# Layernorm of x1 in two halves in a decoder layer's first stage

### Which function is being tuned?

```python
def _L0_attn_ref(x, Wq, Wk, Wv, Wo, bo):
    q = softmax(x @ Wq, axis=-1)
    k = softmax(x @ Wk, axis=-2)
    v = x @ Wv
    ctx = einsum('bnd,bne->bde', k, v) * scale
    y = einsum('bnd,bde->bne', q, ctx) / D_OUT
    return y @ Wo + bo

x = _layernorm(x + _L0_attn_ref(x, ...))          # x1: 4 x 1024 x 512, float32
x = _layernorm(x + _L0_xattn_ref(x, ctx_512, ...)) # needs x1 @ Wq, Wk, Wcq, Wv and ctx_512 @ Wck, Wcv
x = _layernorm(x + _L0_ffn_ref(x, ...))            # experts
```

### What was edited?

The first four tiles are normalised between the y tiles five and six, and turned on TensorE ahead of the eighth y tile. The second four are normalised behind the eighth, and turned behind the third entry of the list of pieces (two strips' pieces and one of the context). Two pieces change places, so that both pieces ahead of the second turn use only the first 512 tokens. The variances and the power of minus a half are computed in two halves. The copies out of PSUM are cut in two in the same way.

```diff
--- before.py
+++ after.py
@@ -159,6 +159,7 @@
         w_split = [wk, wq, *w_heads, w_v, w_kc, w_vc]
         w_scale = [1.0, 1.0] + [WEIGHT] * 6
         EARLY = 2
+        X1_TURN, LATE_TURN = 7, 3
         XT_BANK = (0, 2, 4, 6, 1, 3, 5, 7)
         Q_ORDER = (4, 5, 6, 7, 0, 1, 2, 3)
 
@@ -180,6 +181,8 @@
             for c in range(C):
                 n = N if w < 3 else S
                 pieces += [(w * C + c, w, c, a, min(BANK, n - a)) for a in range(0, n, BANK)]
+
+        pieces[1], pieces[2] = pieces[2], pieces[1]
         for g in range(CG):
             pieces.insert(3 * g + 2, ("context", g))
         HP = len(pieces)
@@ -305,8 +308,10 @@
                 pool.wait_ge(x_split, b + 1)
                 pool.wait_ge(xbo_ready, b * NT + NT)
                 pool.dma_start(x[:, :, :], x_dram[next_row(b)]).then_inc(x_loaded, 16)
-                pool.wait_ge(var_ready, b * 2 + 2)
-                pool.tensor_tensor(rstd[:, :], var_eps[:, :], const.minus_half[:, :], ALU.pow).then_inc(rstd_ready, 1)
+                for half in (slice(0, NT // 2), slice(NT // 2, NT)):
+                    pool.wait_ge(var_ready, b * 4 + (2 if half.start == 0 else 4))
+                    pool.tensor_tensor(rstd[:, half], var_eps[:, half], const.minus_half[:, half], ALU.pow)\
+                        .then_inc(rstd_ready, 1)
                 pool.wait_ge(piece_psum, b * PIECES + (piece_of_ctx + 1))
                 load_ctx(pool, next_row(b))
                 pool.wait_ge(x1_stored, b * 16 + 16)
@@ -383,24 +388,32 @@
                         last = pe.transpose(ps[:, t, cols(c)], q_e[:, t, cols(c)], ident[:, :])
                     last.then_inc(qt_psum, 1)
 
-                for t in range(NT):
-                    pe.wait_ge(qt_ready, b * NT + (t + 1))
-                    product(pe, ps[:, t, :], lambda i, j: q_t[i][:, j, cols(t)], lambda i, j: m_mat[i][:, j, :], C)\
-                        .then_inc(y_psum, 1)
-
-                for t in range(NT):
+                def turn_x1(t):
                     pe.wait_ge(x1_ready, b * NT + (t + 1))
                     for c in range(C):
                         last = pe.transpose(ps[:, t, cols(c)], x1[:, t, cols(c)], ident[:, :])
                     last.then_inc(x1t_psum, 1)
 
+                for t in range(NT):
+                    if t == X1_TURN:
+                        for i in range(NT // 2):
+                            turn_x1(i)
+                    pe.wait_ge(qt_ready, b * NT + (t + 1))
+                    product(pe, ps[:, t, :], lambda i, j: q_t[i][:, j, cols(t)], lambda i, j: m_mat[i][:, j, :], C)\
+                        .then_inc(y_psum, 1)
+
                 pe.wait_ge(ctx_loaded, b * 32 + 32)
                 pe.wait_ge(w_ready, C + len(w_split))
                 for p, piece in enumerate(pieces):
+                    if p == LATE_TURN:
+                        for t in range(NT // 2, NT):
+                            turn_x1(t)
                     if p >= 8:
                         pe.wait_ge(piece_done, b * PIECES + (p - 7))
-                    elif p < 2:
-                        pe.wait_ge(x1t_ready, b * NT + (p + 1) * (NT // 2))
+                    elif p == 0:
+                        pe.wait_ge(x1t_ready, b * NT + NT // 2)
+                    elif p == LATE_TURN:
+                        pe.wait_ge(x1t_ready, b * NT + NT)
                     bank = ps[:, p % 8, :]
                     if piece[0] == "context":
                         g = piece[1]
@@ -435,15 +448,15 @@
 
             return part[:, t, :].rearrange("p (c n) -> p c n", c=C)
 
-        def high_copy(b, psum_sem, high_sem, dst, tile=feature_tile, banks=range(NT)):
-
-            for t in range(NT):
+        def high_copy(b, psum_sem, high_sem, dst, tile=feature_tile, banks=range(NT), some=range(NT)):
+
+            for t in some:
                 nc.scalar.wait_ge(psum_sem, b * NT + (t + 1))
                 nc.scalar.activation(tile(dst[0], t), bank_chunks(banks[t]), ACT.Copy).then_inc(high_sem, 1)
 
-        def low_copy(b, high_sem, ready_sem, dst, tile=feature_tile, banks=range(NT)):
-
-            for t in range(NT):
+        def low_copy(b, high_sem, ready_sem, dst, tile=feature_tile, banks=range(NT), some=range(NT)):
+
+            for t in some:
                 nc.vector.wait_ge(high_sem, b * NT + (t + 1))
                 nc.vector.tensor_tensor(tile(dst[1], t), bank_chunks(banks[t]), tile(dst[0], t), ALU.subtract)\
                     .then_inc(ready_sem, 1)
@@ -497,9 +510,11 @@
                     act.activation(m_mat[0][:, c, :], ps[:, C + c, :], ACT.Identity, scale=k_scale[:, c:c + 1])\
                         .then_inc(mh_ready, 1)
                 high_copy(b, qt_psum, qh_ready, q_t)
-                high_copy(b, x1t_psum, x1h_ready, x_t)
+                high_copy(b, x1t_psum, x1h_ready, x_t, some=range(NT // 2))
 
                 for p, piece in enumerate(pieces[:HP]):
+                    if p == LATE_TURN:
+                        high_copy(b, x1t_psum, x1h_ready, x_t, some=range(NT // 2, NT))
                     if piece[0] == "context":
                         act.wait_ge(piece_psum, b * PIECES + (p + 1))
                         src, cols = ctx_group(p, piece[1])
@@ -574,29 +589,52 @@
 
                 dve.wait_ge(qrec_ready, b * 2 + 2)
                 dve.wait_ge(xbo_ready, b * NT + NT)
+                def aggregate(t):
+                    dve.bn_aggr(mean_var[:, t, :], stats[:, t, :]).then_inc(mv_ready, 1)
+
+                def variance(half):
+
+                    last = half * 4 + 3
+                    dve.wait_ge(mv_ready, b * NT + last)
+                    dve.wait_ge(stats_ready, b * NT + last + 1)
+                    dve.tensor_scalar(var_eps[:, last - 3:last], mean_var[:, last - 3:last, 1], EPS, None, ALU.add)\
+                        .then_inc(var_ready, 1)
+                    aggregate(last)
+                    dve.wait_ge(mv_ready, b * NT + last + 1)
+                    dve.tensor_scalar(var_eps[:, last:last + 1], mean_var[:, last:last + 1, 1], EPS, None, ALU.add)\
+                        .then_inc(var_ready, 1)
+
+                def normalise(t):
+                    dve.wait_ge(rstd_ready, b * 2 + t // 4 + 1)
+                    dve.tensor_scalar(x1[:, t, :], x1[:, t, :], mean_var[:, t, 0:1], rstd[:, t:t + 1],
+                                      ALU.subtract, ALU.mult).then_inc(x1_ready, 1)
+
                 for t in range(NT):
                     dve.wait_ge(y_psum, b * NT + (t + 1))
                     if t:
                         dve.wait_ge(stats_ready, b * NT + t)
                     dve.scalar_tensor_tensor(out=x1[:, t, :], in0=ps[:, t, :], scalar=q_rec[:, t:t + 1],
                                              in1=x1[:, t, :], op0=ALU.mult, op1=ALU.add).then_inc(r_ready, 1)
-                    if t:
-                        dve.bn_aggr(mean_var[:, t - 1, :], stats[:, t - 1, :]).then_inc(mv_ready, 1)
+                    if t % 4:
+                        aggregate(t - 1)
                     dve.wait_ge(r_ready, b * NT + (t + 1))
                     dve.bn_stats(stats[:, t, :], x1[:, t, :]).then_inc(stats_ready, 1)
-                dve.wait_ge(mv_ready, b * NT + (NT - 1))
-                dve.wait_ge(stats_ready, b * NT + NT)
-                dve.tensor_scalar(var_eps[:, 0:NT - 1], mean_var[:, 0:NT - 1, 1], EPS, None, ALU.add).then_inc(var_ready, 1)
-                dve.bn_aggr(mean_var[:, NT - 1, :], stats[:, NT - 1, :]).then_inc(mv_ready, 1)
-                dve.wait_ge(mv_ready, b * NT + NT)
-                dve.tensor_scalar(var_eps[:, NT - 1:NT], mean_var[:, NT - 1:NT, 1], EPS, None, ALU.add).then_inc(var_ready, 1)
-                dve.wait_ge(rstd_ready, b + 1)
-                for t in range(NT):
-                    dve.tensor_scalar(x1[:, t, :], x1[:, t, :], mean_var[:, t, 0:1], rstd[:, t:t + 1],
-                                      ALU.subtract, ALU.mult).then_inc(x1_ready, 1)
-                low_copy(b, x1h_ready, x1t_ready, x_t)
+                    if t == 3:
+                        variance(0)
+                    if t in (4, 5):
+                        normalise(2 * (t - 4))
+                        normalise(2 * (t - 4) + 1)
+                    if t == X1_TURN - 1:
+                        low_copy(b, x1h_ready, x1t_ready, x_t, some=range(NT // 2))
+                variance(1)
+                if X1_TURN == NT:
+                    low_copy(b, x1h_ready, x1t_ready, x_t, some=range(NT // 2))
+                for t in range(4, NT):
+                    normalise(t)
 
                 for p, piece in enumerate(pieces[:HP]):
+                    if p == LATE_TURN:
+                        low_copy(b, x1h_ready, x1t_ready, x_t, some=range(NT // 2, NT))
                     dve.wait_ge(hi_ready, b * HP + (p + 1))
                     if piece[0] == "context":
                         src, cols = ctx_group(p, piece[1])
```

### What did one profiled run look like?

The page is one execution under the profiler, slowest core; times in us unless marked ns, Lnnn a source line. Parts: engine busy times, 40 slices in busy tenths (PEclk is TensorE's granted clock), DMA queues, the critical chain, the costliest instruction groups (busy, mean ns, idle before and its releaser), DMA issues. The chain is left out here.

```text
span 3224.7 us, 49393 instructions
## 1 busy us (share of the span) xinstructions
PE 3030.6 (94%) x18302; PEld 1274.2 (40%) x18302; DVE 2085.0 (65%) x4131; ACT 1694.9 (53%) x3271; POOL 1876.7 (58%) x839
## 2 busy tenths in 40 slices
PE   5999999999998999999999999999999999959877
PEld 3444444444443333333333333333333333314344
DVE  5344344344344877777877777787777777707766
ACT  4232232232130576766766676676667667644545
POOL 1010010010002599898989889898998989875657
PEclk8999999999998899999999999999999999979989
DMA  5034034034037375476457547545754754447454
GB/s 199 1 125 134 1 125 134 1 125 134 1 131 189 79 148 117 101 154 128 98 126 149 117 100 154 128 100 125 149 118 98 154 128 99 99 101 252 161 153 130
DMA packets 202402, 384.32 MB, mean 119 GB/s; under 512 B 39229, under 2 KB 115951, under 8 KB 186162
## 3 DMA queue, kind: packets, MB, share of 16 engines
q1 hardware_dynamic: 174818, 227.15, 24.8%
q0 software_dynamic: 26768, 152.95, 21.8%
q10 hardware_dynamic: 576, 1.05, 0.1%
HBM read 166.57 MB, written 98.36 MB: 82 GB/s over the span
## 5 line engine op out<-in xcount | busy, mean ns | idle before, releaser
L975 POOL TENSOR_TENSOR pool_sum<-pool_sum,prob 128x2048 f32<-128x2048 f32 (+2 forms) x352 | 1429.9, 4062 | 180.8 <-ACT prob L1153 155.1
L1181 DVE TENSOR_REDUCE part_cross<-ps_max 128x1 f32<-128x400 f32 (+1 forms) x2048 | 1012.5, 563 | 253.3 <-PE ps_max L1029 252.2
L1153 ACT ACTIVATE prob<-ps_score 128x512 f32<-128x512 f32 (+4 forms) x1984 | 959.7, 573 | 410.7 <-PE ps_score L1044 311.0
L1029 PE MATMUL ps_max<-ks,qs 96*128 96x400 f16 (+5 forms) x2816 | 894.1, 339 | 17.5 <-DMA qs<-qc_scratch 15.3
L1044 PE MATMUL ps_score<-qs,ks 97*128 97x512 f16 (+4 forms) x2432 | 863.2, 365 | 10.6 <-ACT dma_sum L1153 2.9
L1029 PEld LDWEIGHTS ps_max<-ks,qs 96*128 96x128 f16 x2816 | 274.3, 98 | 553.4 <-DVE part_cross L1181 296.1
L1181 DVE TENSOR_REDUCE part_self<-ps_max 128x1 f32<-128x512 f32 (+3 forms) x768 | 376.1, 546 | 125.2 <-PE ps_max L1029 80.3
L1063 PE MATMUL ps_y<-prob,vs 128*32 128x512 f32 (+4 forms) x3968 | 440.8, 557 | 0.0
L1044 PEld LDWEIGHTS ps_score<-qs,ks 97*128 97x128 f16 (+1 forms) x2432 | 239.6, 99 | 263.8 <-ACT prob L1153 117.3
L606 DVE SCALAR_TENSOR_TENSOR strips<-ps,b_heads,strips 128x512 f16<-128x512 f32 (+1 forms) x160 | 111.0, 703 | 196.9 <-ACT strips L512 196.6
L309 POOL TENSOR_TENSOR rstd<-var_eps,minus_half 128x8 f32<-128x8 f32 x4 | 6.7, 1668 | 387.6 <-DVE var_eps L592 387.6
(11 more groups left out here) (262 smaller groups left out, 4285.9 us busy)
## 6 DMA issues: line engine op xcount, KB each, us to landing
dma_sum<-prob POOLq DMA_DIRECT2D x112, 1024.0 KB, 7.6
ks<-kc_scratch SPq DMA_DIRECT2D x51, 400.2 KB, 8.6
rec<-rec_scratch SPq DMA_DIRECT2D x256, 64.0 KB, 2.1
qs<-qc_scratch SPq DMA_DIRECT2D x102, 128.0 KB, 8.1
vs<-vc_scratch SPq DMA_DIRECT2D x17, 768.0 KB
kc_scratch<-strips SPq DMA_DIRECT2D x32, 400.2 KB, 3.4
vc_scratch<-v_out SPq DMA_DIRECT2D x48, 256.0 KB, 2.3
qs<-q_scratch SPq DMA_DIRECT2D x96, 128.0 KB, 4.6
```

The lines of the kernel that those rows point to most:

```text
L975: pool.tensor_tensor(total[0:k, :, f:BANK], total[0:k, :, f:BANK], home(s)[0:k, :, f:BANK], ALU.add)\
L1029: last = pe.matmul(bank[:, 0:n_k], qs[a][p][0:HL, c, h, t * P:(t + 1) * P], ks[a][p][0:HL, h, k0:k0 + n_k], start=True, stop=True)
L1153: act.activation(home(s)[0:k, h, f:BANK], ps_score[0:k, n % SCORES, f:BANK], ACT.Exp, scale=SCALE / WEIGHT ** 2).then_inc(prob_ready, 1)
L1181: dve.tensor_reduce(part[a][:, u, i:i + 1], bank[:, 0:n_k], AX.X, ALU.max).then_inc(max_done, 1)
```

### How fast was the old version?

| what | before |
|---|---|
| median of three runs | 3225.84 us |
| the profiled execution | 3226.46 us |
| its span | 3224.7 us |
| TensorE busy (PE) | 3030.6 us, 94% |
| VectorE busy (DVE) | 2085.0 us, 65% |
| GpSimd busy (POOL) | 1876.7 us, 58% |
| ScalarE busy (ACT) | 1694.9 us, 53% |
| power for rstd on GpSimd, L309, 4 times | 6.7 us, mean 1668 ns |

### What happened to the run time?

Run time stayed within half a per cent, down by 0.28%.

The changed kernel took 3218.01 us, median of 10 runs (3216.29 to 3218.43), against 3225.65 us of the kernel before in the same comparison: a ratio of 0.9972 with a 95% interval of 0.9965 to 0.998, or 7.6 us less. It is faster, by about half of the 16 us forecast.

What follows compares the result with a forecast made beforehand. The prediction took TensorE to bound the kernel where the change acts, idle only for the layernorm. 4 us a row, 16 us over four rows, gave 3210 us, between 3204 and 3219, with chance 0.88 for faster.

Steps and rivals of the forecast that it cites:

- the 16 us forecast: Whole kernel: 4 us saved in each of four rows ahead of the fourth piece, all reaching the end.
- What bounds the kernel there: Where the change acts: TensorE is the limit, idle only for the layernorm, so time saved ahead of the pieces reaches the end.
- The size of a row's gain: Third row: the fourth piece can start at about 655.6 us, before at about 660.0; 4 us a row.
- the spacing of the y tiles: Third row: y tiles come 2.59 us apart, so the seventh ends at 641.2 us.
- the turn at full clock: Turning half of x1 on TensorE takes 1.83 us at full clock.
- VectorE's chain: Third row: last y tile at 645.6 us, normalising from 649.4 to 651.3, then three lower halves and four copies, to about 655.6.
- The gap that stays: TensorE still idles some 2.5 us, because two copies of the second half queue behind the pieces on VectorE.
- strongest way to the other side: Clock falls in the remaining gap, half speed lasts into the pieces; 5 us a row, near 3230 us; slower had chance 0.04.

### Why was the prediction right in direction and twice too large?

The main cause of the measured outcome: the change puts half of the turn, its copies and two pieces into time in which TensorE stood still, which is worth 4.26 us a row (132.41 to 128.15 in the first row). In three of the four rows TensorE's clock then falls to half behind the one gap that is left, and 1.68 us of this is given back (129.83). With ten useless matmuls in that gap, all four rows took 128.15 us and the kernel 4.0 us less.

- **What bounds the kernel there.** The prediction said that TensorE is the limit and stands still only for the layernorm, so that time saved ahead of the pieces reaches the end. Within a row it does: with the gap filled, the 4.3 us by which the fourth piece starts earlier are still there at the end of each of the four rows (4.25 to 4.70 us).
- **The size of a row's gain.** About 4 us (4.4 by its own sum, 660.0 less 655.6) were forecast from the spacing of the y tiles, the turn at full clock and VectorE's chain; 4.26 were measured where the clock stayed up. A power of 128x4 took 1.01 us against 1.67 for 128x8, which the prediction had not counted.
- **The gap that stays.** Some 2.5 us were forecast, 2.38 measured. The reason given was that the second half's copies queue on VectorE behind the low parts of three pieces. That was mostly wrong, and the size came out right partly by luck: with the copies put ahead of those low parts the gap was still 2.09 us and the time the same, 3216.63 against 3216.06 us. What fills the gap is the chain from TensorE's turn through ScalarE's copy to VectorE's four copies (2.48 us).
- **The step that failed: the clock behind that gap.** The sum, 16 us over four rows, held nothing for it. The prediction had a falling clock only as its strongest way to the other side, at 5 us a row. In the runs it cost 1.68 us a row in three rows, 5.06 us in all, as the filled gap shows (517.65 to 512.59 us over the rows); what was left of the gain in the rows was 12.40 us. The mistake was to count a gap of half the old length as free, though the profile before showed a fallen clock behind the long one. It could also mislead the other way: in the kernel before, the clock fell in or right behind the long gap in every row and cost nothing in five rows out of eight in two executions (0.27 to 0.58 us in the other three), since with the clock kept up by twenty filler matmuls its rows still took 132.40 us and the kernel 3228.34 us, no change. There the slow turn ran beside VectorE's normalising and copies, which mostly set the first piece's start; in the changed kernel the half clock falls on a piece, which nothing else hides.
- **What the total shows of it.** Of the 12.40 us in the rows, the first comparison shows 7.6 and a second one 10.2 (3226.22 to 3216.06). So the fallen clock in the rows is one part of what the forecast of 16 us missed, and a loss of 4.8 or 2.2 us outside the rows, for which the prediction also had no term, is the other. The first profiled pair lost 3.39 us ahead of the first y tile and 1.18 us between rows. The work ahead of the first y tile is the same in both kernels, and that tile came at 143.05 and 145.96 us in two executions of the kernel before, at 146.44 and 143.73 in two of the changed one: this is spread of single executions and no effect of the change. Between the rows the clock fell three times in both executions of the changed kernel and twice in both of the kernel before, at about 1 us each; whether the change brings the third fall was not tested. How often each kernel meets which start was not measured beyond these.
- **Which part brings the gain.** With the second half turned ahead of the first piece, and only the first half hidden, a row took 131.03 to 132.60 us and the time, 3223.90 us, could not be told from the 3226.50 before. Hiding the first half alone leaves TensorE idle for 3.88 us behind the last y tile. It is the pair of pieces on the first 512 tokens that covers the second half's layernorm.

### What carries over to other kernels?

When work is moved into a wait of TensorE, look at what runs right behind the wait that is left: if it is work on TensorE's own path, price the half clock there, and if it runs beside a slower chain of another engine, the half clock may cost nothing. A row that repeats is better read in all its repeats than in one, since the clock differs between them. Where a short gap can't be closed, a few matmuls without use in it can pay: here ten a row were worth 4.0 us.

### What did the runs show of the hardware?

The same gap does not always bring the clock down. In two executions of the changed kernel TensorE stood still for 2.38 us at the same place in all four rows, and the granted clock stayed at 1.00 in the first row and fell (0.53 to 0.54 over the 3.63 us behind it) in the other three; with a gap of 2.09 us it was again the last three rows of four. In or right behind the gaps of 4.46 us in the kernel before and of 3.88 us in the variant with the second half turned early it fell in every row; behind gaps of 1.82 us (the kernel before with fillers) and 0.21 us (the changed one with fillers) it fell in none. Why the first row was spared was not tested. In both executions of the changed kernel the first fall behind the gap was recorded 266.8 us after the first y tile was added, though that tile came at 146.44 and 143.73 us, so where the clock falls repeated with the kernel.

The Trainium skill, "TensorE: Matmul & The Clock Gate", section "Part 1: The HAM clock gate (the "warmup" mystery)", says that the window in which the chip watches TensorE runs freely and isn't restarted by a kernel. That would let equal gaps end differently, and let the start vary between executions as it did here from 142.99 to 146.44 us; the rows agree with it but don't show the window.

At the half and the full level the matmuls of 512 columns started 0.43 and 0.22 us apart. The Trainium skill, "TensorE: Matmul & The Clock Gate", section "Wait — 56ns, not 53.3ns?", has 426.7 and 215.7 ns for them, and this trace agrees.
